# Accumulating transfers for attention's tiles and experts' rows, and V's outside sums spread by a transfer and weighed by GpSimd

### What is the reference?

```python
xn = layernorm(x)                                    # x: 8 x 1024 x 512, f32
q, k, v = (xn @ W.T + b for each of Wq, Wk, Wv)      # reshape(b, 16 heads, 1024, 32): no transpose
mask = (j >= i - 128) & (j < i + 128)
scores = where(mask, q k^T, 0.0) * 32 ** -0.5        # outside the band: score 0, not -inf
attn = softmax(scores) @ v                           # so every V row outside the band has weight e^(0 - max)
logits = xn @ w_router; top1, gate                   # 32 experts, capacity 320 tokens each
y = (silu(buf @ w_gate) * (buf @ w_up)) @ w_down     # per expert, 512 x 512 weights
out = x + attn + (xn + gate * y of the token's expert, if accepted)
```

### What does the change do?

GpSimd's add of `x + xn` becomes a transfer that adds: `x + xn` is stored straight to `out`, and `ao`'s tiles are added to it. Each expert's rows are scaled by the gate and scattered with an add, so the gather of base rows goes; the scatter of one expert waits for that of the one before. The outside sums are picked by one matmul per group into an 8 x 128 tile, go to DRAM, and come back over 128 partitions in two transfers; GpSimd weighs them. The sums move from step 2 to step 0, their turn from step 3 to step 1 (ahead of the projections), the pick to step 2.

```diff
@@ TensorE
             def far_sums(q):
-                w.wait_ge(s_route, ROUTE * min(q + 1, NQ - 1) + R_LOGIT)
-                w.wait_ge(s_add, 2 * q)
+                w.wait_ge(s_logT, min(q + 1, NQ - 1) + 1)
+                w.wait_ge(s_add, 2 * q - 1)
...
-            def far_part(s):
-                q, T = divmod(s, NT)
-                h, t0 = s // 4, (T // 4) * 4
+            def far_part(q):
                 w.wait_ge(s_frow, q + 1)
                 w.wait_ge(s_pick, 1)
...
-                for t in range(4):
-                    m = e.matmul(p_misc[:, t * P:(t + 1) * P],
-                                 far_pick_r[:, t0 + t:t0 + t + 1].broadcast_to([2 * NT, P]), far_rows[:, q % 2, :],
-                                 start=True, stop=True)
-                m.then_inc(s_far, 1)
+                e.matmul(p_misc[0:NT, 0:P], far_pick_r[:], far_rows[:, q % 2, :], start=True,
+                         stop=True).then_inc(s_far, 1)
...
+                if T == 1 and q < NQ:
+                    far_sums_turn(q)
                 chunk(q, T, 0)
                 chunk(q, T, 1)
...
-                if T == 3 and q < NQ:
-                    far_sums_turn(q)
+                if T == 2 and q < NQ:
+                    far_part(q)
...
-                if T == 0 and q > 0 or T == 4:
-                    far_part(s - 1)
...
-                if T == 2 and q < NQ:
+                if T == 0 and q < NQ:
                     far_sums(q)
@@ ScalarE
+            def far_tiles_out(q):
+                w.wait_ge(s_far, q + 1)
+                w.wait_ge(s_outside, 16 * q)
+                e.activation(far_tiles[:], p_misc[0:NT, 0:P], ACT.Copy).then_inc(s_ftile, 1)
@@ VectorE
-                e.tensor_tensor(cols(far_e[:]), cols(p_misc[:]), wide(eo), ALU.mult).then_inc(s_fare, 1)
                 w.wait_ge(s_dsum, 2 * h + 2)
                 e.reciprocal(tg(rden[:, par, four, :]), tg(den[:, par, four, :])).then_inc(s_den, 1)
...
-                    w.wait_ge(s_yb[x_ % 2], 16 * NR * (x_ // 2 + 1))
-                    e.scalar_tensor_tensor(out=yb[:, x_ % 2, r, part], in0=ybank[n % 3][:, part],
-                                           scalar=gate_of[:, r, x_:x_ + 1], in1=yb[:, x_ % 2, r, part],
-                                           op0=ALU.mult, op1=ALU.add).then_inc(s_y, 1)
+                    w.wait_ge(s_ys[x_ % 2], 16 * NR * (x_ // 2))
+                    e.tensor_scalar(yb[:, x_ % 2, r, part], ybank[n % 3][:, part], gate_of[:, r, x_:x_ + 1], None,
+                                    ALU.mult).then_inc(s_y, 1)
@@ GpSimd
+            def far_weigh(s):
+                q, T = divmod(s, NT)
+                h, par, t0 = s // 4, q % 2, (T // 4) * 4
+                w.wait_ge(s_spread, 16 * (h + 1))
+                w.wait_ge(s_eout, s + 1)
+                e.tensor_tensor(cols(far_e[:]), cols(far_e[:]), wide(tg(e_out[:, par, t0:t0 + 4, :])),
+                                ALU.mult).then_inc(s_fare, 1)
...
-                e.tensor_tensor(ao[:, t, :], ao[:, t, :], late[:, r, :], ALU.add).then_inc(s_resdone, 1)
+                    e.dma_start(out_rows[tt * P:(tt + 1) * P, :], ao[:, t, :],
+                                accum_op=ALU.add).then_inc(s_store[t], 16)
...
             def scatter_y(x_):
+                if x_:
+                    w.wait_ge(s_ys[(x_ - 1) % 2], 16 * NR * ((x_ - 1) // 2 + 1))
...
-                        oob_is_err=False).then_inc(s_ys[x_ % 2], 16)
+                        oob_is_err=False, compute_op=ALU.add).then_inc(s_ys[x_ % 2], 16)
...
-            gather_base(0)
...
-                    gather_base(x_ + 1)
@@ the DMA queue (SP)
-                e.dma_start(sum_rows[tt * P:(tt + 1) * P, :], res[:, r, :]).then_inc(s_sum[r], 16)
+                e.dma_start(out_rows[tt * P:(tt + 1) * P, :], res[:, r, :]).then_inc(s_sum[r], 16)
...
+            def far_out(q):
+                w.wait_ge(s_ftile, q + 1)
+                w.wait_ge(s_spread, 32 * (q - 1))
+                e.dma_start(outside[q % 2].rearrange("(t c) -> t c", c=P), far_tiles[:]).then_inc(s_outside, 16)
+
+            def far_spread(h):
+                q, half = divmod(h, 2)
+                w.wait_ge(s_outside, 16 * (q + 1))
+                w.wait_ge(s_norm, 4 * h)
+                e.dma_start(far_e[:], outside[q % 2, 4 * half * P:4 * (half + 1) * P].unsqueeze(0).broadcast_to(
+                    [P, 4 * P])).then_inc(s_spread, 16)
```

More of the change, by code:

```diff
@@ L54, in build @@
     SR = 8
-    LR = 3
     NR = -(-CAP // P)
@@ L71, in build @@
     xn_rows = nc.dram_tensor("xn_rows", [TOK, E], F32, kind="Internal").ap()
-    sum_rows = nc.dram_tensor("sum_rows", [TOK, E], F32, kind="Internal").ap()
     v_rows = nc.dram_tensor("v_rows", [TOK, E], F32, kind="Internal").ap()
+    outside = nc.dram_tensor("outside", [2, S // P * P], F32, kind="Internal").ap()
     slot_table = nc.dram_tensor("slot_table", [SLOTS, 2], F32, kind="Internal").ap()
@@ L87, in build @@
         turned_count[s_, jj_] = moved[jj_ == 1]
-    late_add_at, late_load_at = {}, {}
+    add_rows_at = {}
     for b_ in range(B):
         for t_ in range(NT):
[L94 to L98, removed]
+            after = (6, 7, 8, 9, 10, 11, 14, 15)[t_] if b_ < B - 1 else 9
+            add_rows_at.setdefault((b_ * QB + QB - 1) * NT + (min(after, 6) if t_ < 4 and b_ == B - 1 else after),
+                                   []).append(b_ * NT + t_)
+    LAST_STEP = max(add_rows_at) + 1
     with ExitStack() as ctx:
@@ L182, in build @@
         far_rows = sb1("far_rows", [2 * NT, 2, P], F32R)
+        far_tiles = sb1("far_tiles", [NT, P])
         far_pick_r = sb1("far_pick_r", [2 * NT, NT], F32R)
         ao = sb1("ao", [P, NT, E])
-        late = sb1("late", [P, LR, E])
         stage_v = sb1("stage_v", [P, TPQ, E])
@@ L233, in build @@
         s_vsum, s_vsplit, s_vturn, s_frow = sem("s_vsum"), sem("s_vsplit"), sem("s_vturn"), sem("s_frow")
[L234 to L237, removed]
+        s_outside, s_spread = sem("s_outside"), sem("s_spread")
+        s_far, s_ftile, s_fare, s_dsum, s_den, s_fin, s_add, s_norm = (sem(n) for n in (
+            "s_far", "s_ftile", "s_fare", "s_dsum", "s_den", "s_fin", "s_add", "s_norm"))
         s_store = [sem(f"s_store{i}") for i in range(NT)]
@@ L243, in build @@
         s_xg = [sem(f"s_xg{i}") for i in range(2)]
-        s_yb = [sem(f"s_yb{i}") for i in range(2)]
         s_ys = [sem(f"s_ys{i}") for i in range(2)]
@@ L355, in route_turn @@
                 w.wait_ge(s_logT, q + 1)
-                if q >= 2:
-                    w.wait_ge(s_fare, 2 * (q - 2) + 2)
+                w.wait_ge(s_frow, q)
                 for t in range(TPQ):
@@ L365, in place @@
                 w.wait_ge(s_route, ROUTE * q + R_HOT + TPQ - 1)
-                if q:
-                    w.wait_ge(s_frow, q)
+                w.wait_ge(s_ftile, q)
                 for t in range(TPQ):
@@ L442, in weigh @@
                 m.then_inc(s_pv, 1)
-            def far_part(s):
-                q, T = divmod(s, NT)
-                h, t0 = s // 4, (T // 4) * 4
+            def far_part(q):
                 w.wait_ge(s_frow, q + 1)
                 w.wait_ge(s_pick, 1)
[L449 to L453, removed]
-                for t in range(4):
-                    m = e.matmul(p_misc[:, t * P:(t + 1) * P],
-                                 far_pick_r[:, t0 + t:t0 + t + 1].broadcast_to([2 * NT, P]), far_rows[:, q % 2, :],
-                                 start=True, stop=True)
-                m.then_inc(s_far, 1)
+                w.wait_ge(s_route, ROUTE * min(q + 1, NQ - 1) + R_LOGIT)
+                w.wait_ge(s_add, 2 * q)
+                e.matmul(p_misc[0:NT, 0:P], far_pick_r[:], far_rows[:, q % 2, :], start=True,
+                         stop=True).then_inc(s_far, 1)
             def finish(s):
@@ L463, in finish @@
                 w.wait_ge(s_att, h + 1)
-                w.wait_ge(s_fare, h + 1)
                 if T >= 4:
+                    w.wait_ge(s_frow, min(q + 1, NQ - 1) + 1)
                     w.wait_ge(s_route, ROUTE * min(q + 2, NQ - 1) + R_LOGIT)
+                else:
+                    w.wait_ge(s_ftile, q + 1)
+                    w.wait_ge(s_route, ROUTE * min(q + 1, NQ - 1) + R_POS + TPQ - 1)
                 for t in range(4):
@@ L714, in step @@
                 ahead, more = q + 1 < NQ, s + 1 < NS
+                if T == 1 and q < NQ:
+                    far_rows_out(q)
                 if T == 7 and q + 2 < NQ:
@@ L724, in step @@
                     logits_out(q + 1)
-                if T == 3 and q < NQ:
-                    far_rows_out(q)
                 if T == 7 and q + 2 < NQ:
@@ L730, in step @@
                     stage_out(q + 1, T // 2, 2 * (T % 2) + 1)
+                if T == 2 and q < NQ:
+                    far_tiles_out(q)
                 turned(s, 0)
@@ L981, in turned, with reciprocals @@
                 e.tensor_copy(probT[:, n % PR, :], p_turn[:, n % 2, :]).then_inc(s_turned[1], 1)
-            def far_weigh(s):
```

(33 more changed lines are left out.)

### What does the profiler show before the change?

The page is one execution under the profiler, slowest core; times in us unless marked ns, Lnnn a source line. Parts: engine busy times, 40 slices in busy tenths (PEclk is TensorE's granted clock), DMA queues, the critical chain, the costliest instruction groups (busy, mean ns, idle before and its releaser), DMA issues.

```text
span 2313.2 us, 58135 instructions
## 1 busy us (share of the span) xinstructions
PE 2223.2 (96%) x21428; PEld 1979.9 (86%) x21428; DVE 1624.2 (70%) x4180; ACT 1489.6 (64%) x4300; POOL 1481.4 (64%) x1955
## 2 busy tenths in 40 slices
PE   5999999999999999999999999988999999999999
PEld 5888888888888888888888888867989898989897
DVE  4788878878788878887788878875555555555543
ACT  2777777877777877777777777874444444444443
POOL 5556755765666665576566566667666666666664
PEclk8999999999999999999999999999999999999999
DMA  5454655655565565565565556456656565656561
GB/s 164 120 135 124 181 138 130 165 146 137 143 172 126 144 169 138 122 171 141 124 167 155 126 145 180 117 155 229 243 180 231 175 236 176 230 176 227 181 227 65
DMA packets 349963, 376.50 MB, mean 163 GB/s; under 512 B 169658, under 2 KB 235366, under 8 KB 347632
## 3 DMA queue, kind: packets, MB, share of 16 engines
q1 hardware_dynamic: 327664, 322.53, 49.4%
q0 software_dynamic: 22016, 50.25, 6.3%
HBM read 196.52 MB, written 88.23 MB: 123 GB/s over the span
## 4 chain that ended last, share of the span: by engine, by line
PE 69%; DVE 10%; SPq 8%; DMA 5%; issue 4%; POOL 2%; ACT 1%; POOLq 0%; DVEq 0%; ACTq 0%
PE p_proj L328 10%; PE p_score L560 10%; PE p_turn L560 9%; PE p_turn L417 8%; PE p_proj L592 8%; SPq L1449 7%; PE p_proj L338 6%; PE p_score L403 5%; DVE prob L970 5%; PE p_att L438 5%; PE p_att L583 2%; PE p_misc L537 2%; DMA q_land<-stage 1%; DMA sum_rows<-res 1%; DVE xt L888 1%
## 5 line engine op out<-in xcount | busy, mean ns | idle before, releaser
L970 DVE CUSTOM_DVE_ANT_0 prob<-p_score,mask 128x384 f32<-128x384 f32 x768 | 576.7, 828 | 141.3 <-PE p_score L403 139.1
L691 ACT ACTIVATE prob<-prob,neg_max 128x384 f32<-128x384 f32 (+1 forms) x1024 | 595.1, 582 | 16.6
L417 PE MATMUL p_turn<-ident,prob 128*128 128x128 f32 x2816 | 432.9, 278 | 8.4 <-ACT prob L691 6.2
L328 PE MATMUL p_proj<-xt,wt 128*128 128x256 f32 x3072 | 401.0, 286 | 10.8 <-DVE xt L888 8.0
L328 PEld LDWEIGHTS p_proj<-xt,wt 128*128 128x128 f32 x3072 | 391.7, 194 | 18.4 <-issue 17.4
L403 PE MATMUL p_score<-ks,qn 96*128 96x384 f32 (+1 forms) x1024 | 343.9, 392 | 27.5 <-DVE row_max L970 18.8
L417 PEld LDWEIGHTS p_turn<-ident,prob 128*128 128x128 f32 x2816 | 331.3, 141 | 38.6 <-ACT prob L691 8.4
L705 ACT ACTIVATE probT<-p_turn 128x512 f32<-128x512 f32 x448 | 262.0, 585 | 130.9 <-PE p_turn L417 130.2
L1236 POOL CAST stage<-stage 128x256 fp32r<-128x256 f32 x256 | 101.5, 397 | 253.6 <-ACT stage L660 252.4
L1249 POOL CAST qn<-q_land 96x1024 fp32r<-96x1024 f32 x128 | 258.7, 2022 | 0.0
L403 PEld LDWEIGHTS p_score<-ks,qn 96*128 96x128 f32 x1024 | 170.9, 192 | 86.1 <-DVE row_max L970 70.9
(11 more groups left out here) (159 smaller groups left out, 4316.3 us busy)
## 6 DMA issues: line engine op xcount, KB each, us to landing
q_land<-stage SPq DMA_DIRECT2D x512, 64.0 KB, 2.1
ks<-stage SPq DMA_DIRECT2D x512, 64.0 KB
wraw_first<-in_L_ffn_w_gate SPq DMA_DIRECT2D x32, 1024.0 KB, 8.5
res<-in_L_attn_x SPq DMA_DIRECT2D x64, 256.0 KB, 3.1
sum_rows<-res SPq DMA_DIRECT2D x64, 256.0 KB, 2.8
xn_rows<-xn SPq DMA_DIRECT2D x64, 256.0 KB, 2.9
q_land<-q_land SPq DMA_DIRECT2D x32, 512.0 KB, 4.3
ks<-ks SPq DMA_DIRECT2D x32, 512.0 KB, 4.7
```

Of the source, the lines that this page charges most:

```text
L328: m = e.matmul(p_proj[:, r, 0:QT], wt[:, which, a, k, f * P:(f + 1) * P], xt[:, b, k, :], start=i == 0, stop=i == 3 * KT - 1)
L417: m = e.transpose(p_turn[:, n % 2, g * P:(g + 1) * P], prob[:, (s * QH + g) % SR, jj * P:(jj + 1) * P], ident[:])
L691: a = e.activation(prob[:, slot, 0:wd], prob[:, slot, 0:wd], ACT.Exp, bias=neg_max[:, par, T, g:g + 1], scale=SCALE, accum_out=row_sum[:, ...
L970: e.tensor_tensor_reduce(prob[:, slot, 0:CH * wd].rearrange("p (t c) -> p c t", c=CH), p_score[:, g % 2, 0:CH * wd].rearrange("p (c t) -> ...
```

### What were the times without the change?

| what | value |
|---|---|
| median of 3 runs | 2313.97 us (2311.69 to 2318.72) |
| profiled execution: its time, its span | 2315.05 us, 2313.2 us |
| PE (TensorE) busy | 2223.2 us, 96% |
| PEld (TensorE's weight loads, beside PE) | 1979.9 us, 86% |
| DVE (VectorE) busy | 1624.2 us, 70% |
| ACT (ScalarE) busy | 1489.6 us, 64% |
| POOL (GpSimd) busy | 1481.4 us, 64% |
| granted TensorE clock, mean | 0.987 |

### What was predicted before the run?

The prediction took TensorE to bound attention. From 2314 us it took 33 off for TensorE's stream, added 6 for the turn of V's sums, took 5 off at the passage and added 1 for the last scatter: 2283 us, range 2258 to 2316.

### Did it help?

The edit cost 1.0% of the run time.

The changed kernel takes 2337.32 us (median of 13 runs, 2328.83 to 2347.40) against 2313.30 us of the kernel before (13 runs, 2309.52 to 2325.57): a ratio of 1.0104, 95% interval 1.0089 to 1.0119. It is slower by about 24 us; the profiled execution took 2335.90 us with a span of 2334.2 us.

The account below looks back on a forecast made before the run.

Parts of the forecast that it names:

- the spreading transfers have several steps to land: In attention: the DMA transfers that bring the outside sums back over partitions have time to spare; no cost in the sum.
- TensorE bounds attention: In a steady stretch of attention TensorE is busy 680 of 700 us, against 576 of VectorE and 441 of GpSimd.
- The term of 33 us: TensorE in attention: spreading matmuls (37 us) give way to one matmul per group (3.5 us), about 33 us less.
- The turn of V's sums, 6 us: In attention, now right behind two score products, TensorE may wait for VectorE's split: 6 us lost over 32 turns.
- The passage to the experts, 5 us: Between attention and experts TensorE idles 9 us of 110; no wait for base rows gives back about half, 5 us.
- 1 us for the last scatter: At the kernel's end: the last adding scatter may land 1 to 2 us later than a plain one; 1 us counted.
- The strongest way to the other side: In attention: GpSimd's late weighing stops VectorE's add, and the scores, for 1.6 us 64 times: 102 us more, 2385 us.

### Why was the prediction wrong?

It said 2283 us, faster; the kernel takes 2337 us, slower.

**The main cause of the outcome.** The changed kernel stores the far tile (the 8 x 128 sums of V picked for a group), waits for it and spreads it from SyncE's in-order queue, in front of the second half of k's moves. The wait is 1.35 us a group on average, 40.4 us over 30 groups, and k's last landing, which had come just in time, now comes late: TensorE waits 40.9 us for it where it waited 5.6. The waits also cost clock: between 100 and 1530 us TensorE was granted 1.2 GHz for 44 us, where it was 25. With that one store moved ahead of k's first moves, bytes and work unchanged, the kernel took 2284 us. A 4 KB store with a wait for its landing, added in this place to a kernel without the spread, cost 40 us.

That the kernel with the store moved takes about the 2283 us of the prediction is luck: its gain is that of the adding transfers, which the prediction put at 5 us, and not the 33 us of TensorE's stream.

**The step that failed: "the spreading transfers have several steps to land".** With that the sum gave the new store, wait and spreads no cost. It looked at the deadline of the transfers and not at what stands behind them in the queue that issues them. The Trainium skill, "DMA: Bandwidth & Descriptors", section "Anatomy of one DMA — SWDGE (gpsimd) path", says that a semaphore wait happens on the issuing sequencer ahead of dispatch, not in the DMA engines. The trace agrees: SyncE issued the store at 911.29 us, did not go on until it had landed at 912.79 us, and issued k's moves behind it from 913.21 us. The rows to see it in were there. In the kernel before, SyncE issued k's doubling and TensorE took up the next group's first scores so (timelines of the two, start and us):

```profile
896.57 0.56 SPq L1459 DMA_DIRECT2D ks<-ks  x1
```

```profile
901.87 0.49 PE L403 MATMUL p_score<-ks,qn 96*128 96x256 f32 x2
```

A doubling takes 4.7 us from issue to landing (the page's median), so k landed within about 0.6 us of its use. Over 30 groups of the trace before, the landing lies 0.9 us (median) ahead of the group's first score. There was no room for 1.35 us: after the change it lies 0.24 to 0.3 us ahead in 28 of 30 groups, and 0.24 us is the least in any run, so there TensorE starts as soon as k is there. With the far transfers issued by ScalarE the median is 1.3 us.

**"TensorE bounds attention."** Half right. It was busy 680 of 700 us, but the q and k chain through SyncE was nearly as long (the 0.9 us above, in a group of 47), and for VectorE's row maximum TensorE waited 75 times, 18.8 us in all. A high busy share does not say that the next chain is long behind.

**The term of 33 us** (eight spreading matmuls a group replaced by one). The stream did get shorter: the pick takes 0.16 us a group (945.33 to 945.49 in the timeline after) in place of twice 0.58, that is 1.0 us less. But the quietest group, from one turn of V's sums to the next, went only from 45.7 to 45.5 us:

| kernel | quietest group, us | mean of 30 groups, us |
|---|---|---|
| before | 45.7 | 47.1 |
| the changed kernel | 45.5 | 48.1 |
| far tile stored earlier | 45.5 | 46.6 |
| far transfers on ScalarE's queue | 45.5 | 46.4 |
| adding transfers alone | 45.7 | 46.4 |
| adding transfers alone, six of eight spreading matmuls left out | 45.1 | 46.2 |

With the far transfers issued by ScalarE, where TensorE hardly waits for k, the kernel took 2280 us, and with the adding transfers alone, so with all eight spreading matmuls a group, 2281 us. So some 0.8 us of the 1.0 went elsewhere in the group. The distances between TensorE's starts in the eight quietest groups of these two kernels say where: 0.3 us is the next point; 0.25 us stands in the step that the turn of V's sums left, where the second score still waits for VectorE's row maximum; 0.2 us stands in two blocks of 24 projection matmuls, without a wait that the trace names. It is not that such a gain never comes through: with six of the eight spreading matmuls left out in their old place, 0.66 us a group, the quietest group fell by 0.5 us. But that kernel's ratio, 0.9841 (0.9801 to 0.9881), is not clear of the 0.9879 (0.9857 to 0.9902) without the cut, and in 15 of its 30 groups k landed within 0.3 us of its use.

**The turn of V's sums, 6 us** (it now comes right behind a pair of scores). About right: after, TensorE goes from the pair of scores to the turn in 0.72 us (935.59 to 936.31, and on average over 32 turns), where a pair otherwise takes 0.43: 0.29 us a group, 9 us.

**The passage to the experts, 5 us, and 1 us for the last scatter.** Right, the first a little small: from the first gate activation to the last it is 8.6 us less, all of it within the first nine activations, and from the last to the end 1.3 us more. In the kernel before VectorE waits 8.6 us there, once, for base rows, and TensorE waits 3.8 us for VectorE and 2.7 us for the third expert's token rows, whose gather stood behind that of the base rows in GpSimd's queue. The change also issues that gather ahead of the wait for attention's stores, which the diff shown leaves out; what each of the two gave was not tried.

**What was missed on the gaining side.** The adding transfers were given 5 us. Alone they gained 28 (2280.69 us, ratio 0.9879), most of it in the first and the last of a sequence's four groups (1.5 and 1.4 us each). They took the late loads and stores off SyncE's queue, where they stood ahead of k's doubling, and off GpSimd 64 adds and 45.9 us of waits for the late stores; which of these counts was not tried. So the sum is 28 us of gain from the adding transfers and, on top of it, about 52 us of loss from the outside sums (1.0104 less 0.9879 is 2.25%).

**The strongest way to the other side**, that GpSimd's product comes late and stops VectorE for its whole length, did not come about: it made VectorE wait 13.5 us in all, not 102, and it takes 1.05 us, not 1.6.

### What carries over to other kernels?

Before putting a store, a wait and a reload on a queue, list what stands behind it there, and by how much its last landing precedes its first use; if that is less than the wait, put other issues between the store and its reload, or take another queue. What is taken off a queue or an engine that feeds a critical chain may gain as well, so count that too. Shortening the busiest engine pays only as far as the next chain is behind it, and how far that is shows in how long before its use the last input lands and in the quietest groups, not in the busy share.

### What did the runs show of the hardware that was not expected?

Here a short stop cost more than its length. In the changed kernel TensorE waited 2.50 us for k until 246.81 us. The windows around it (the granted clock is the last figure but two):

```profile
247.00:256.50 9.50, 9.50 (x55) 9.00 (x56) 5.20 (x15) 4.50 (x16) 4.13 (x5) 0.68 1.04 207
256.60:263.30 6.70, 6.61 (x141) 5.87 (x140) 4.03 (x13) 5.13 (x17) 4.29 (x6) 1.00 0.46 83
```

Part of the 9.5 us after the wait ran at 1.2 GHz, then 2.4 GHz came back; 24 projection matmuls took 3.89 us there and 3.10 us in a group without it. Between 100 and 1530 us all eight stretches at 1.2 GHz of the changed kernel begin within 4 us of the start of a TensorE wait of 2.0 to 2.8 us (seven for k, one for GpSimd's copy of q); three other waits for k of such length were followed by none. Over the same time the record of the granted clock has 25 us at 1.2 GHz before, 44 us after, 10 us with the tile stored earlier and 7 us with the adding transfers alone.

The adding scatters of 256 KB land later than the plain ones (8.6 us against 7.0 at the median) and hold GpSimd longer (1.64 us against 1.04 an issue). They cost at most the 1.3 us at the end: from the tenth gate activation to the last the experts take the same time before and after.
